# Degrees from the row sum of the loaded adjacency minus a fetched diagonal, in place of a masked copy

## The chip, the cores and the metric

The kernel runs on one core of a Trainium2 chip. The metric is the device time of one execution in microseconds (us), the median of several runs. The engines named below are TensorE (PE; PEld is its weight load), VectorE (DVE), ScalarE (ACT), GpSimd (POOL) and SyncE (SP), whose queue issues most DMAs.

## The reference, cut to what matters

128 graphs of 128 nodes with 128 features pass through four graph layers, each with a residual and a layer norm: a hyperbolic aggregation, a gated recurrent unit that runs five times over the edges, a normalised aggregation, and a convolution with its own layer norm. The third layer is the one that the change touches:

```python
diag = jnp.diagonal(adj_hat, axis1=-2, axis2=-1)
d = adj_hat.sum(axis=-1) - diag
d_inv_sqrt = jnp.power(d, -0.5)
dad = d_inv_sqrt[:, :, None] * adj_hat * d_inv_sqrt[:, None, :]
h = jnp.einsum('bnd,od->bno', x, W) + b
return jnp.einsum('bnm,bmo->bno', dad, h)
```

Here `adj_hat` is the input adjacency, 128x128 per graph, in float32. Each node needs one degree `d`: the sum of its row without the element on the diagonal.

## The kernel before, in words

The 128 graphs are cut into NB = 8 batches of 16; a batch has G = 4 groups of C = 4 graphs, and a group is one tile of 128 partitions by 512 values. The recurrent unit needs S = L*G = 20 slots per batch: slot t works on group t % 4 in step t // 4. Each slot runs the same skeleton on every engine: PE computes the gates into PSUM (lines 998 to 1070), ACT applies sigmoid and tanh (L580 for r_s, L626, L651 for c_s), DVE combines (L778, L782, L788, L792), and POOL computes the difference d_s (L444) and the low half of the new state hs_st (L526). The low and high halves go through a transposing DMA on SP (L379) and come back as matmul operands some slots later.

The work of the other layers is laid into these slots. It is written by hand: `due(b, t, FIRST, ahead)` yields group g at slot FIRST + g of a batch, and the constants PRE_* and POST_* at the top say where each step lies. PRE steps prepare the next batch while the current one is in its recurrent slots; POST steps finish the batch before. All engines walk over b = -1 to 9 and t = 0 to 19 in the same order, in program order within an engine, and are tied together by counting semaphores. Iteration b = -1 has only PRE steps and the set-up of the weights; iterations 0 to 6 prepare batches 1 to 7; iteration 7 has no PRE step.

The steps around the change are these. SP loads the adjacency of batch b + 2 in slots 16 to 19 (L348, called at L401) into `adj_in`, 256 KB per group. In slots 9 to 12 (PRE_OFF) POOL multiplies a group of `adj_in` with `offdiag`, a 128x128 tile of ones with zeros on the diagonal, into one of two `adj_off` buffers (L448). In slots 10 to 13 (PRE_DEG) DVE, ahead of its recurrent work of that slot, waits for that product and reduces it along the row into 4 columns of `degree` (L773). In slots 13 to 16 POOL takes the power of -1/2 of it (L532); DVE copies both to the POST buffers in slot 8 of the next batch (L872). PE turns the same `adj_in` tile in slots 10 to 13 (L1074), and ACT copies the result (L643). From slot 10 on POOL makes x_tan (L493), and PE uses it a slot later (L1059). POOL builds `ident` and `offdiag` at the start (L425 to L436); CONSTS counts the constants that others wait for.

Of the kernel before, what the change touches and what calls it, by code (L numbers as in the profile page):

```python
# [23 lines left out]
ALU = mybir.AluOpType  # L24
# [3 lines left out]
P = 128  # L28
# [85 lines left out]
def build(nc, x, adj, nodemask, weight, w_ih, w_hh, b_ih, b_hh, w2, b2, w_rel, b_rel, w_root, gamma, beta, out):  # L114
# [5 lines left out]
    with ExitStack() as ctx:  # L120
        def sb(name, shape, dt=F32):
            return ctx.enter_context(nc.sbuf_tensor(name, shape, dt))
# [12 lines left out]
        offdiag = sb("offdiag", [P, P])  # L135
# [30 lines left out]
        adj_off = sb("adj_off", [P, 2, C, P])  # L166
# [67 lines left out]
        mask_in = sem("mask_in")  # L234
        out_stored = sems("out_stored", G)
        names = """sumsq_done adj_off_done degree_done adjT_ps adjT_ready art_step art_ln_done dinv_pre_done
# [9 lines left out]
        (sumsq_done, adj_off_done, degree_done, adjT_ps, adjT_ready, art_step, art_ln_done, dinv_pre_done,  # L246
# [57 lines left out]
        def graphs(row):  # L304

            return row[:, :].unsqueeze(1).broadcast_to([P, C, P])

# [14 lines left out]
        CONSTS = 10  # L322
# [18 lines left out]
        def _(sp):  # L341
# [23 lines left out]
            ]  # L365
            for (dst, src), s in zip(loads, s_w[3:]):
                sp.dma_start(dst, src, allow_slow_non_contiguous=True).then_inc(s, 16)

# [4 lines left out]
            def slot(b, t):  # L373
                for m, u in earlier(b, t, 1):
                    if u < SN:
                        split, = counts(SN * m + u + 1)
                        ge(sp, s_set_act, SET_MASK)
                        ge(sp, hl_ready, split)
                        sp.dma_start_transpose(n_st[:, u % G].rearrange("p s c d -> p (s c) d"),  # L379
                                               hs_st[:, u % G].rearrange("p s w -> p (s w)")).then_inc(n_turned[u % G], 16)  # L380
                if t == 5 and live(b):
                    at, read = counts(b * BG, G * b)
                    ge(sp, s_set_act, SET_MASK)
                    ge(sp, v2_done, read)
                    sp.dma_start(mask_post[:, :], maskT[:, bass.ds(at, BG)]).then_inc(mask_in, 16)
                    for g in range(G):
                        x1_there, = counts(G * b + g + 1)
                        ge(sp, x1_ready, x1_there)
                        sp.dma_start(x1_post[:, g], x1_pre[:, g]).then_inc(x1_post_in[g], 16)
# [34 lines left out]
        def _(pool):  # L424
            pool.memset(ident[:, :], 0.0).then_inc(s_const, 1)  # L425
            pool.memset(offdiag[:, :], 1.0).then_inc(s_const, 1)
# [5 lines left out]
            pool.wait_ge(s_const, CONSTS - 2)  # L432
            for tile, fill in ((ident, 1.0), (offdiag, 0.0)):
                pool.affine_select(out=tile[:, :], in_=tile[:, :], compare_op=ALU.not_equal, fill=fill, base=0,
                                   pattern=[[-1, P]], channel_multiplier=1).then_inc(s_const, 1)
            pool.wait_ge(s_const, CONSTS)  # L436

            def slot(b, t):
# [6 lines left out]
                for p, g in due(b, t, PRE_OFF, 1):  # L445
                    ge(pool, adj_loaded[g], 16 * (p + 1))
                    ge(pool, degree_done, G * p + g - 1)
                    pool.tensor_tensor(adj_off[:, g % 2], adj_in[:, g], graphs(offdiag), ALU.mult)\  # L448
                        .then_inc(adj_off_done, 1)
# [211 lines left out]
        def _(dve):  # L661
# [79 lines left out]
            def slot(b, t):  # L741
# [27 lines left out]
                for p, g in due(b, t, PRE_DEG, 1):  # L769
                    if g == 0:  # L770
                        ge(dve, deg_moved, p)
                    ge(dve, adj_off_done, G * p + g + 1)
                    dve.tensor_reduce(degree[:, C * g:C * g + C], adj_off[:, g % 2], AX.X, ALU.add)\  # L773
                        .then_inc(degree_done, 1)
# [344 lines left out]
```

## Time and profile before

| | us |
|---|---|
| median of 3 runs | 1073.83 (1072.92 to 1073.98) |
| profiled execution, its own time | 1072.79 |
| its span, first to last instruction | 1071.1 |
| PE / DVE / ACT / POOL busy | 967.8 / 858.5 / 877.7 / 786.2 |

Granted TensorE clock over the span: 0.971 of full speed. In the profile an instruction is named by its line in kernel.py; a row of the timeline gives its start, its duration, engine, line, operation and tiles (out<-in), and in brackets the idle time of the engine before it and what ended that. "Busy" does not say what sets the time: the recurrent slots have different lengths, and what ends last differs from slot to slot. The steady iterations repeat to about 0.02 us, one every 122.8 us, so one of them stands for the others; the rows below are from iteration 1 (169 to 292 us) unless they say otherwise.

### The profile page before, as it was taken

How to read it: one execution, taken by the hardware profiler on the slowest of the kernel's cores; microseconds unless marked ns; L12 is line 12 of the kernel's file. 1: busy time of each engine (PE TensorE's matmuls, PEld its weight loads, DVE VectorE, ACT ScalarE, POOL GpSimd, SP SyncE). 2: the span in 40 equal slices, each digit the busy share in tenths (PEclk: the TensorE clock that was granted, in tenths of full speed). 3: DMA queues.
4: the chain of work that ended last, by engine and by line, in shares of the span. 5: the costliest groups of instructions: out<-in, count | busy, mean ns of one | idle time of the engine just before them, and what ended most of it. 6: DMA issues, size and time to landing. Idle time of an engine off the chain costs nothing.

```text
span 1071.1 us, 20957 instructions
## 1 busy us (share of the span) xinstructions
PE 967.8 (90%) x6252; PEld 608.0 (57%) x6252; DVE 858.5 (80%) x2742; ACT 877.7 (82%) x1993; POOL 786.2 (73%) x1070
## 2 busy tenths in 40 slices
PE   3588999999899999999899999999899998999965
PEld 1444545576556755566455755666455764666455
DVE  2656688978988889878988889879889789868665
ACT  3687889888998789888898889987898888976643
POOL 2566797958886897958978698858978688865462
PEclk9679999999999999999999999999999999999968
DMA  5054333324633345234533345233553242234201
GB/s 120 11 118 98 91 80 90 90 51 98 129 51 80 80 92 120 62 74 100 110 69 80 70 101 127 41 88 92 100 97 81 56 103 50 50 78 101 59 1 40
DMA packets 233536, 86.44 MB, mean 81 GB/s; under 512 B 173905, under 2 KB 225233, under 8 KB 233425
## 3 DMA queue, kind: packets, MB, share of 16 engines
q1 hardware_dynamic: 231968, 84.38, 35.9%
q8 instruction: 52, 0.85, 0.4%
q10 hardware_dynamic: 1456, 0.72, 0.3%
q14 instruction: 60, 0.48, 0.2%
HBM read 17.90 MB, written 8.39 MB: 25 GB/s over the span
## 4 chain that ended last, share of the span: by engine, by line
PE 40%; POOL 20%; DVE 19%; issue 9%; ACT 8%; DMA 2%; SPq 1%; DVEq 0%; POOLq 0%; ACTq 0%
POOL hs_st L526 5%; POOL d_s L444 5%; DVE res L848 3%; PE p_b L1020 3%; PE p_b L1021 3%; PE p_a L1042 3%; DVE h_st L792 3%; DVE p_z L788 3%; PE p_agg L984 3%; POOL deg_pre L532 3%; PE p_a L897 3%; PE p_n L963 3%; DVE st L725 2%; PE p_r L967 2%; PE p_r L964 2%
## 5 line engine op out<-in xcount | busy, mean ns | idle before, releaser
L526 POOL TENSOR_TENSOR hs_st<-h_st,hs_st 128x512 f16<-128x512 f32 x128 | 149.4, 1167 | 163.3 <-ACT hs_st L631 163.3
L778 DVE SCALAR_TENSOR_TENSOR p_n<-p_n,bias_hn,r_s 128x512 f32<-128x512 f32 x160 | 120.9, 756 | 118.6 <-ACT r_s L580 118.5
L444 POOL TENSOR_TENSOR d_s<-h_st,c_s 128x512 f32<-128x512 f32 x128 | 162.5, 1270 | 31.0 <-ACT c_s L651 30.9
L580 ACT ACTIVATE r_s<-p_r,bias_rz,down 128x512 f32<-128x512 f32 x160 | 124.8, 780 | 6.5 <-PE p_r L967 6.3
L626 ACT ACTIVATE p_z<-p_z,bias_rz,down 128x512 f32<-128x512 f32 x160 | 119.6, 748 | 11.3 <-PE p_z L967 9.9
L651 ACT ACTIVATE c_s<-p_n,bi,down 128x512 f32<-128x512 f32 x160 | 123.8, 774 | 0.3 <-PE p_n L967 0.3
L631 ACT ACTIVATE hs_st<-h_st 128x512 f16<-128x512 f32 x128 | 80.1, 626 | 48.6 <-DVE h_st L792 48.5
L788 DVE TENSOR_TENSOR p_z<-p_z,d_s 128x512 f32<-128x512 f32 x160 | 110.5, 691 | 6.0 <-POOL d_s L444 4.8
L792 DVE TENSOR_TENSOR h_st<-p_z,c_s 128x512 f32<-128x512 f32 x160 | 110.7, 692 | 5.5
L782 DVE TENSOR_TENSOR agg_lo<-p_agg,agg_hi 128x512 f16<-128x512 f32 x160 | 109.2, 683 | 4.2 <-ACT agg_hi L587 2.0
L573 ACT ACTIVATE res<-res,ln 128x128 f32<-128x128 f32 x256 | 105.4, 493 | 8.6 <-POOL ln L488 4.9
L587 ACT ACTIVATE agg_hi<-p_agg 128x512 f16<-128x512 f32 x160 | 96.3, 602 | 17.0 <-PE p_agg L984 16.8
L963 PE MATMUL p_n<-agg_hi,v_hi 128*128 128x512 f16 x160 | 61.3, 383 | 31.6 <-DVE p_n L778 31.1
L984 PEld LDWEIGHTS p_agg<-linked,n_st 128*128 128x128 f16 x1024 | 67.5, 98 | 35.8 <-DMA n_st<-hs_st 6.8
L984 PE MATMUL p_agg<-linked,n_st 128*128 128x128 f16 x1024 | 78.1, 219 | 4.3 <-DMA n_st<-hs_st 4.3
L963 PE MATMUL p_r<-agg_hi,v_hi 128*128 128x512 f16 x160 | 60.9, 381 | 0.0
L964 PE MATMUL p_r<-agg_hi,v_lo 128*128 128x512 f16 x160 | 60.9, 380 | 0.0
L967 PE MATMUL p_r<-agg_lo,v_hi 128*128 128x512 f16 x160 | 60.7, 379 | 0.0
L963 PE MATMUL p_z<-agg_hi,v_hi 128*128 128x512 f16 x160 | 60.6, 379 | 0.0
L964 PE MATMUL p_z<-agg_hi,v_lo 128*128 128x512 f16 x160 | 60.6, 379 | 0.0
L967 PE MATMUL p_z<-agg_lo,v_hi 128*128 128x512 f16 x160 | 60.6, 379 | 0.0
L964 PE MATMUL p_n<-agg_hi,v_lo 128*128 128x512 f16 x160 | 60.6, 379 | 0.0
(206 smaller groups left out, 2906.7 us busy)
## 6 DMA issues: line engine op xcount, KB each, us to landing
x_in<-in_x_dram SPq DMA_DIRECT2D x32, 256.0 KB, 3.5
adj_in<-in_adj_dram SPq DMA_DIRECT2D x32, 256.0 KB, 2.9
x_post<-x_pre SPq DMA_DIRECT2D x32, 256.0 KB, 2.5
adjT_post<-adjT_pre SPq DMA_DIRECT2D x32, 256.0 KB, 2.6
out_dram<-v SPq DMA_DIRECT2D x32, 256.0 KB, 2.5
n_st<-hs_st SPq DMA_TRANSPOSE x128, 3.1
hs_first<-n_first SPq DMA_TRANSPOSE x32, 3.7
res<-in_L_gnn_weight_dram ACTq DMA_DIRECT2D x1, 320.0 KB, 5.5
```

Source lines behind the costliest of these rows:

```text
L444: pool.tensor_tensor(d_s[:, u % 2], h_old[:, u % G], c_s[:, u % 2], ALU.subtract).then_inc(d_ready, 1)
L526: pool.tensor_tensor(hs_st[:, u % G, 1], h_st[:, u % G], hs_st[:, u % G, 0], ALU.subtract)\
L580: act.activation(r_s[:, t % 2], p_r[:, :], ACT.Sigmoid, bias=bias_rz[:, 0:1], scale=down[:, 0:1])\
L626: act.activation(p_zg[t % 2][:, :], p_zg[t % 2][:, :], ACT.Sigmoid, bias=bias_rz[:, 1:2], scale=down[:, 1:2]).then_inc(z_ready, 1)
L651: act.activation(c_s[:, u % 2], p_n[u % 2][:, :], ACT.Tanh, bias=bi[:, 2:3], scale=down[:, 2:3])\
L778: dve.scalar_tensor_tensor(out=p_n[t % 2][:, :], in0=p_n[t % 2][:, :], scalar=bias_hn[:, 0:1], in1=r_s[:, t % 2], op0=ALU.add, op1=ALU.mul ...
L788: dve.tensor_tensor(p_zg[u % 2][:, :], p_zg[u % 2][:, :], d_s[:, u % 2], ALU.mult).then_inc(zd_done, 1)
L792: dve.tensor_tensor(h_st[:, u % G], p_zg[u % 2][:, :], c_s[:, u % 2], ALU.add).then_inc(h_done, 1)
L963: pe.matmul(bank[:, :], hi, xh, start=start, stop=False, skip_group_check=onto)
L964: pe.matmul(bank[:, :], lo, xh, start=False, stop=False, skip_group_check=onto)
L967: return pe.matmul(bank[:, :], hi, xl, start=False, stop=stop, skip_group_check=onto)
L984: last = pe.matmul(p_agg[:, P * c:P * c + P], n_old[:, g, part, c], linked[:, g, P * c:P * c + P], start=(part == 0), stop=(part == 1))
```

## The change

`offdiag`, `adj_off`, the semaphore `adj_off_done` and the masked multiplication on POOL are taken out. DVE reduces `adj_in` itself into a new tile `row_sum`, then waits for its own result and for `diag`, and subtracts `diag` from `row_sum` into `degree`. `diag` holds 16 graphs by 128 nodes and is filled by a DMA of single elements, one for batch 0 after the weight loads, and then one in slot 19 of each iteration for the batch after next, once the degrees of the next batch have been computed. The diff, cut to its core:

```diff
-        adj_off = sb("adj_off", [P, 2, C, P])
+        diag = sb("diag", [P, BG])
+        row_sum = sb("row_sum", [P, BG])
...
+            def load_diag(at):
+                src = adj[bass.ds(at, BG), :, :].rearrange("c i j -> c (i j)")[:, 0:P * P:P + 1].rearrange("c i -> i c")
+                sp.dma_start(diag[:, :], src, allow_slow_non_contiguous=True).then_inc(diag_in, 16)
+
             for (dst, src), s in zip(loads, s_w[3:]):
                 sp.dma_start(dst, src, allow_slow_non_contiguous=True).then_inc(s, 16)
+
+            load_diag(0)
...
+                if t == S - 1 and live(b + 2):
+                    at, read = counts((b + 2) * BG, G * (b + 2))
+                    ge(sp, degree_done, read)
+                    load_diag(at)
...
-            pool.memset(offdiag[:, :], 1.0).then_inc(s_const, 1)
...
-                for p, g in due(b, t, PRE_OFF, 1):
-                    ge(pool, adj_loaded[g], 16 * (p + 1))
-                    ge(pool, degree_done, G * p + g - 1)
-                    pool.tensor_tensor(adj_off[:, g % 2], adj_in[:, g], graphs(offdiag), ALU.mult)\
-                        .then_inc(adj_off_done, 1)
...
-                    ge(dve, adj_off_done, G * p + g + 1)
-                    dve.tensor_reduce(degree[:, C * g:C * g + C], adj_off[:, g % 2], AX.X, ALU.add)\
-                        .then_inc(degree_done, 1)
+                    ge(dve, adj_loaded[g], 16 * (p + 1))
+                    dve.tensor_reduce(row_sum[:, C * g:C * g + C], adj_in[:, g], AX.X, ALU.add)\
+                        .then_inc(row_sum_done, 1)
+                    ge(dve, row_sum_done, G * p + g + 1)
+                    ge(dve, diag_in, 16 * (p + 1))
+                    dve.tensor_tensor(degree[:, C * g:C * g + C], row_sum[:, C * g:C * g + C],
+                                      diag[:, C * g:C * g + C], ALU.subtract).then_inc(degree_done, 1)
```

## Rows read from the trace of the kernel before

**Rows 1.** The page, busy time, share of the span and instructions of each engine.

```profile
PE 967.8 (90%) x6252; PEld 608.0 (57%) x6252; DVE 858.5 (80%) x2742; ACT 877.7 (82%) x1993; POOL 786.2 (73%) x1070
```

**Rows 2.** Busy time by stretch: stretch, length, engines, clock, DMA; slots 8-13, then 16.

```profile
core 0: us, PE busy (x) PEld busy (x) DVE busy (x) ACT busy (x) POOL busy (x), PEclk, DMA share, GB/s
219.33:259.35 40.02, 40.02 (x281) 28.15 (x281) 33.12 (x100) 34.08 (x71) 29.04 (x30) 1.00 0.35 80
270.91:276.89 5.98, 4.67 (x30) 2.50 (x29) 5.27 (x20) 4.82 (x11) 5.90 (x9) 1.00 0.40 88
```

**Rows 3.** Line 448 by itself, then its first and last piece on the chain.

```profile
L448 POOL TENSOR_TENSOR adj_off<-adj_in,offdiag x32: 1260/1272/1283, 12.1 to 863.5; 128x512 f32<-128x512 f32 x32
...
249.36 1.27 POOL adj_off L448
...
863.46 1.27 POOL adj_off L448
```

**Rows 4.** Timeline of DVE, slots 10 to 12.

```profile
234.18 0.65 DVE L773 TENSOR_REDUCE deg_pre<-adj_off 128x4 f32<-128x512 f32 x1
...
240.81 0.65 DVE L773 TENSOR_REDUCE deg_pre<-adj_off 128x4 f32<-128x512 f32 x1
241.38 0.75 DVE L778 SCALAR_TENSOR_TENSOR p_n<-p_n,bias_hn,r_s 128x512 f32<-128x512 f32 x1
...
247.59 0.65 DVE L773 TENSOR_REDUCE deg_pre<-adj_off 128x4 f32<-128x512 f32 x1
248.87 0.76 DVE L778 SCALAR_TENSOR_TENSOR p_n<-p_n,bias_hn,r_s 128x512 f32<-128x512 f32 x1 [0.62 <-ACT r_s L580]
...
251.04 0.69 DVE L792 TENSOR_TENSOR h_st<-p_z,c_s 128x512 f32<-128x512 f32 x1
```

**Rows 5.** Timeline of POOL in the same slots, the d_s instructions.

```profile
233.70 1.27 POOL L444 TENSOR_TENSOR d_s<-h_st,c_s 128x512 f32<-128x512 f32 x1
...
240.64 1.27 POOL L444 TENSOR_TENSOR d_s<-h_st,c_s 128x512 f32<-128x512 f32 x1
...
248.14 1.27 POOL L444 TENSOR_TENSOR d_s<-h_st,c_s 128x512 f32<-128x512 f32 x1
```

**Rows 6.** Timeline of PE and ACT: who uses what DVE made.

```profile
245.40 0.38 PE L963 MATMUL p_n<-agg_hi,v_hi 128*128 128x512 f16 x1
...
251.06 0.38 PE L963 MATMUL p_n<-agg_hi,v_hi 128*128 128x512 f16 x1
...
251.94 0.62 ACT L631 ACTIVATE hs_st<-h_st 128x512 f16<-128x512 f32 x1
...
254.74 0.60 ACT L587 ACTIVATE agg_hi<-p_agg 128x512 f16<-128x512 f32 x1 [0.32 <-PE p_agg L984]
```

**Rows 7.** Line 878 by itself; timeline: small DVE instructions and POOL beside them.

```profile
L878 DVE SCALAR_TENSOR_TENSOR ln<-deg_post,mv x32: 161/660/1069, 192.8 to 1042.1; 128x4 f32<-128x4 f32 x32
...
179.86 1.16 POOL L526 TENSOR_TENSOR hs_st<-h_st,hs_st 128x512 f16<-128x512 f32 x1 [2.15 <-ACT hs_st L631]
180.17 0.87 DVE L859 TENSOR_SCALAR art<-sumsq 128x4 f32<-128x4 f32 x1
...
198.99 1.27 POOL L444 TENSOR_TENSOR d_s<-h_st,c_s 128x512 f32<-128x512 f32 x1
199.22 1.07 DVE L878 SCALAR_TENSOR_TENSOR ln<-deg_post,mv 128x4 f32<-128x4 f32 x1
```

**Rows 8.** The page on DMA (first and last row); timeline of SP and PEld between.

```profile
q1 hardware_dynamic: 231968, 84.38, 35.9%
...
8.30 0.77 SPq L367 DMA_DIRECT2D bi<-in_L_gnn_b_ih_dram  x1
...
166.95 1.24 SPq L394 DMA_TRANSPOSE hs_first<-n_first  x1
...
177.26 0.10 PEld L963 LDWEIGHTS p_r<-hs_first,u_hi 128*128 128x128 f16 x1
...
hs_first<-n_first SPq DMA_TRANSPOSE x32, 3.7
```

**Rows 9.** Timeline of POOL at the start of the kernel.

```profile
32.73 1.04 POOL L493 TENSOR_TENSOR x_tan<-x_in,tan_scale 128x512 f32<-128x512 f32 x1 [18.15 <-DVE tan_scale L738]
```

More of the change, by code:

```diff
@@ L134, in build @@
         ident = sb("ident", [P, P])
-        offdiag = sb("offdiag", [P, P])
         half16 = sb("half16", [P, 2, BG])
@@ L234, in build @@
         mask_in = sem("mask_in")
+        diag_in = sem("diag_in")
         out_stored = sems("out_stored", G)
-        names = """sumsq_done adj_off_done degree_done adjT_ps adjT_ready art_step art_ln_done dinv_pre_done
+        names = """sumsq_done row_sum_done degree_done adjT_ps adjT_ready art_step art_ln_done dinv_pre_done
             deg_moved x_tan_ready sup_ps sup_ready sup_sq_done ball_step v1_done st1_done mv1_ready x1_ready
@@ L245, in build @@
             ln1_ready ln2_ready ln3_ready ln3_back ln4_ready""".split()
-        (sumsq_done, adj_off_done, degree_done, adjT_ps, adjT_ready, art_step, art_ln_done, dinv_pre_done,
+        (sumsq_done, row_sum_done, degree_done, adjT_ps, adjT_ready, art_step, art_ln_done, dinv_pre_done,
          deg_moved, x_tan_ready, sup_ps, sup_ready, sup_sq_done, ball_step, v1_done, st1_done, mv1_ready, x1_ready,
@@ L302, in run @@
                     slot(b, t)
-        def graphs(row):
-            return row[:, :].unsqueeze(1).broadcast_to([P, C, P])
         def columns(small, g):
@@ L321, in build @@
         EPS_C, EPS_4_C, MINUS_C = 0, 1, 2
-        CONSTS = 10
+        CONSTS = 8
         LN3_SUM, LN3_ROOT, LN3_NORM, LN3_BACK = 4, 5, 6, 7
@@ L431, in _ @@
                 pool.memset(consts16[:, k], value).then_inc(s_const, 1)
[L432 to L435, printed above, removed]
+            pool.wait_ge(s_const, CONSTS - 1)
+            pool.affine_select(out=ident[:, :], in_=ident[:, :], compare_op=ALU.not_equal, fill=1.0, base=0,
+                               pattern=[[-1, P]], channel_multiplier=1).then_inc(s_const, 1)
             pool.wait_ge(s_const, CONSTS)
```

## The prediction

> **What bounds the kernel now.** I read the page first. PE is busy 90% of the span, but ACT, DVE and POOL are busy 82, 80 and 73% [rows 1], so no engine is the bound everywhere and the share alone settles nothing; the question is which engine ends last in slots 9 to 13, where the change acts. The busy time by stretch answers that. Over slots 8 to 13, 40.02 us, PE is busy for 40.02 us at full clock, while DVE is busy 33.12, ACT 34.08 and POOL 29.04 us [rows 2]. The reader is to see that PE has no hole there at all, and every other engine has several us of slack. It is otherwise further on: in slot 16 PE is busy 4.67 of 5.98 us and POOL 5.90 [rows 2]. There POOL and DVE set the pace. The change takes nothing out of that stretch.
>
> The chain of waits seems to say something else. It has `adj_off` L448 on it once per steady iteration, in slot 12, first at 249.36 us and last at 863.46 us; I count six such pieces of 1.27 us [rows 3]. But a chain names one path where two are equally tight. In slot 12 the POOL path and PE's unbroken row of matmuls run side by side, and taking an instruction out of one leaves the other. So I go by the stretch, and keep the chain as a rival.
>
> **What is removed.** 32 POOL instructions of 1.27 us, 40.7 us of POOL [rows 3]. The four of each iteration lie in slots 9 to 12, where PE never waits [rows 2]; what POOL makes there (d_s, x_tan, the low half of the state) arrives before PE, ACT or DVE asks for it. I cost it at 0. The cover is PE's own work; if PE were faster in that stretch, the removal could be worth up to the rival's price below. Two instructions that built `offdiag` go from the start of the kernel; POOL later sits idle for 18.15 us there, waiting for tan_scale [rows 9], so 0 again.
>
> **What is added on DVE.** The reduction has the same size and reads another tile: 0.65 us as before [rows 4], no change. It no longer waits for POOL, but for a load that landed a batch earlier. Behind it comes a subtract of 128x4, 28 times in the recurrent iterations and 4 times at the start. A small DVE instruction runs in 0.16 us when nothing is in its way (the least of L878, [rows 7]), and it must wait for the reduction to end: L778 now starts 0.57 us after L773 starts, while the reduction is still draining [rows 4]. With the subtract I reckon 0.65 + 0.05 + 0.16 = 0.86 us, that is 0.29 more. The 0.05 for the semaphore is my estimate; it matters little.
>
> That is the price without company. The trace has a worse one. L878, just as small and with two inputs in SBUF, takes 161 ns at least, 660 at the median and 1069 at most [rows 7]. At 199.22 us it starts while POOL's d_s is running (198.99, 1.27 us), and it ends 0.03 us after d_s ends: 199.22 + 1.07 = 200.29 against 200.26 [rows 7]. So such an instruction is held until POOL's large one has finished. The subtract has the same shape, two inputs in SBUF, and DVE reaches it just when POOL runs d_s. Going through iteration 1 (the other five steady ones are alike):
> - Slot 10: the subtract is ready at 234.18 + 0.70 = 234.88; d_s ends at 234.97 [rows 4, 5]. Held 0.1, so L778 and all behind it on DVE move by 0.29 + about 0.05 = 0.3 us.
> - Slot 11: L773 moves to 241.1, the subtract is ready at 241.8 and held until d_s ends at 240.64 + 1.27 = 241.91 [rows 5]. L778 starts near 241.95 and not at 241.38: 0.6 late, and ends at 242.7. PE takes its result at 245.40 [rows 6]: 2.7 us to spare.
> - Slot 12: L773 at 248.2, ready 248.9, held until 248.14 + 1.27 = 249.41 [rows 5]. L778 starts at 249.45 and not 248.87, its earlier wait of 0.62 for r_s being eaten up; it ends at 250.2, and PE asks at 251.06 [rows 6]: 0.85 to spare. L792 moves by some 0.4 from 251.04 [rows 4], its result is there at 252.1, and ACT wanted it at 251.94 [rows 6]: ACT is 0.2 late. ACT then waits 0.32 us for PE at L587 anyway [rows 6], so it has caught up within the slot.
> - Slot 13: what is left is under 0.4 us, and L778 waits there for r_s as in slot 12, for longer. Nothing reaches slot 14.
>
> Sum for the iteration: PE is held for 0.0 us. In iteration 0, without POST work, DVE has more slack still.
>
> The Trainium skill states this holding as a rule, and it speaks against the change: the page "SBUF — State Buffer", section "Who interferes with whom", says that a DVE instruction with two SBUF inputs contends with a GpSimd instruction that reads SBUF, and that the later one blocks fully. The trace agrees with 1.07 in place of 0.16 us [rows 7]. By the page too the sum stays 0, as long as only one POOL instruction is waited out.
>
> **What is added on SP and the DMA queues.** One DMA per batch of 16 x 128 = 2048 single elements; the trace has none of that size. Issue: the load of `bi`, 384 single elements, holds the queue 0.77 us [rows 8]; in proportion 4.1 us is the upper end, 0.77 the lower, and I take 3, nearer to the proportion. In slot 19 SP would issue it just ahead of the hs_first transpose that now goes out at 166.95 us and lands 3.7 us later, at 170.65; PE loads the result at 177.26 [rows 8]: 6.6 us of slack. Transfer: the queue moved 231968 packets in 35.9% of 16 x 1071.1 us, 26.5 ns a packet on average [rows 8], and 2048 of these on 16 engines are 3.4 us. That average is of packets mostly 256 bytes or more, so it is an upper end; the lower one is near 0. Even the two upper ends run one after the other, 4.1 + 3.4 = 7.5 us, would overrun the slack by only 0.9 us, 6 us over seven batches; at my values (3 us, most of the transfer under it) nothing is late. The new wait for the degrees is met six slots earlier. Behind it on SP stand the hs_first transposes and the adjacency load, which isn't read for half a batch.
>
> A page has a far worse price. "DMA: Bandwidth & Descriptors" in the Trainium skill gives, under "Measured (HBM→SBUF, 128 partitions, SWDGE, issued from GpSimd)", about 10.5 ns for each packet of a 64-packet transfer, all engines together; an estimate by that figure is 21 us for 2048, and the transposes behind it would be late by some 15 us a batch. The row speaks against it: 26.5 ns on each of 16 engines is 1.7 ns together, for larger packets [rows 8].
>
> At the start the DMA for batch 0 is the last of SP's list and is read after 33 us; it hides. The sum is 0 against the profiled execution's own 1072.79 us (span 1071.1), which lies 1.0 below the median of the runs, 1073.83. I forecast the median unchanged, **1073.8 us**.
>
> **The rivals.**
> - *Faster, the chain is right.* The six pieces of L448 on it are real: 6 x 1.27 = 7.6 us, giving 1066.2. For it: the chain. Against it: PE without a hole in 40.02 us [rows 2]. Chance 0.07.
> - *Slower, held by two POOL instructions.* With `adj_off` gone, x_tan follows d_s at once. If DVE loses the moment in between, the subtract also waits for x_tan, 1.04 us [rows 9]. In slot 12 L778 would then start near 250.45 and end at 251.2, past PE's 251.06, and ACT's copy L631 would come 1.2 us late; ACT's slack of 0.3 leaves 0.9 us per iteration, 5.4 us for six: 1079.2. It decides as soon as DVE is held past 250.3 in slot 12. Against it: L859 was held by L526 from 180.17 and ended at 181.04, 0.02 us after L526, with another large POOL instruction right behind [rows 7]. DVE got in between. Chance 0.14.
> - *Slower, DVE's lag stays.* If the 0.6 us of slot 12 isn't absorbed, six times 0.6 is 3.6 us: 1077.4. Against it are the waits for r_s and PE's lead. Chance 0.09.
> - *Slower, the element DMA.* It passes the slack of 6.6 us in slot 19. It decides from there, and each us beyond costs up to 7 us. At twice the two upper ends, 15 us, it is 8.4 x 7 = 59 us: 1133. Chance 0.04.
> - *It does not do what it says:* POOL's time stays because the subtracts hold POOL's next instruction in turn. A 0.16 us subtract can cost POOL 5 us in all at most, where it has slack; the time stays as forecast, so it has no number of its own.
>
> **How the numbers follow.** Unchanged has 0.66. Slower has 0.14 + 0.09 + 0.04 = 0.27, faster 0.07. About 0.2%, 2.1 us, is what a measurement of this kernel can tell from no change. The range reaches up to the rival of 1079.2 and down by little more than the spread of the runs: 1071.5 to 1079.5. Left out are 0.07 and 0.04.
>
> **What would show it.** L448 gone from POOL, POOL's busy time near 746 us; DVE's subtract with durations between 0.16 and 1.2 us, ending with POOL's d_s; L778 in slot 12 about 0.6 us later against PE's row of matmuls; PE still without a hole in slots 8 to 13, and the steady iteration still 122.8 us. PE waiting for DVE in slots 11 to 13, or for hs_first in slots 0 to 3, would make the forecast wrong on the slow side; a shorter slot 12 on the fast side.

## The result and the profile after

| | before | after |
|---|---|---|
| median of nine runs each, us | 1073.67 | 1076.82 |
| from, to, us | 1072.51 to 1074.06 | 1076.14 to 1078.51 |
| profiled execution, own time and span, us | 1072.79, 1071.1 | 1077.0, 1075.2 |

The ratio is 1.0034, with an interval of 1.0024 to 1.0044: the changed kernel is slower by some 3 us, more than a measurement of this kernel leaves open. The forecast was no change.

The page of after, busy time (beside it [rows 1]):

```profile
PE 970.5 (90%) x6252; PEld 609.0 (57%) x6252; DVE 874.4 (81%) x2774; ACT 877.6 (82%) x1993; POOL 748.3 (70%) x1036
```

POOL has lost 37.9 us, as the change says, and the time went up. DVE has gained 15.9 us. The durations of the 32 subtractions come to 13.3 us, and those of an old line, L759, have gone from 5.2 to 10.9; some of both runs beside other instructions. The subtractions (one line by itself: least, median and most ns):

```profile
L777 DVE TENSOR_TENSOR deg_pre<-row_sum,diag x32: 161/222/911, 34.0 to 873.9; 128x4 f32<-128x4 f32 x32
```

I cut each execution at the starts of ACT's r_s (L580), which come once per slot, and at every twentieth for an iteration. The six steady iterations of before take 122.79 to 122.84 us. Those of after take 123.27 to 123.30, except for iteration 1 (123.65) and iteration 5 (124.28). The sum over the six is 4.17 us longer. The rest of the two spans is no part of it: the first r_s comes 1.85 us later in after, iteration 0 is 0.41 shorter and what follows iteration 6 is 1.5 shorter. The first r_s came anywhere from 63.8 to 68.1 us in the runs below, whatever the kernel.

Within the steady iteration the 0.45 us have a place. Slot 12 is 0.07 longer, slot 13 0.27 (5.97 to 5.98 in place of 5.71) and slot 14 0.11. Timelines of DVE and POOL of after, iteration 1, slots 12 and 13 (start, duration, engine, line, operation, out<-in; in brackets the wait before it):

```profile
250.02 0.85 DVE L777 TENSOR_TENSOR deg_pre<-row_sum,diag 128x4 f32<-128x4 f32 x1
250.80 0.75 DVE L782 SCALAR_TENSOR_TENSOR p_n<-p_n,bias_hn,r_s 128x512 f32<-128x512 f32 x1
...
254.40 1.13 DVE L759 TENSOR_SCALAR ball<-sup_sq 128x4 f32<-128x4 f32 x1
255.45 0.67 DVE L773 TENSOR_REDUCE row_sum<-adj_in 128x4 f32<-128x512 f32 x1
256.15 0.60 DVE L777 TENSOR_TENSOR deg_pre<-row_sum,diag 128x4 f32<-128x4 f32 x1
256.68 0.75 DVE L782 SCALAR_TENSOR_TENSOR p_n<-p_n,bias_hn,r_s 128x512 f32<-128x512 f32 x1
...
258.65 0.69 DVE L796 TENSOR_TENSOR h_st<-p_z,c_s 128x512 f32<-128x512 f32 x1
```

```profile
249.59 1.27 POOL L449 TENSOR_TENSOR d_s<-h_st,c_s 128x512 f32<-128x512 f32 x1
...
254.20 1.30 POOL L526 TENSOR_TENSOR hs_st<-h_st,hs_st 128x512 f16<-128x512 f32 x1 [1.11 <-ACT hs_st L631]
255.47 1.27 POOL L449 TENSOR_TENSOR d_s<-h_st,c_s 128x512 f32<-128x512 f32 x1
```

In slot 12 the subtraction is held by d_s, 0.85 us, and ends with it (250.87), as worked out. But then DVE is 0.28 us late, and L759, an old small instruction that the change doesn't touch, starts 0.20 us behind POOL's hs_st and takes 1.13 us. In before it started 0.17 us ahead of hs_st, and DVE then stood idle for 1.11 us:

```profile
252.67 0.17 DVE L759 TENSOR_SCALAR ball<-sup_sq 128x4 f32<-128x4 f32 x1
252.74 0.68 DVE L773 TENSOR_REDUCE deg_pre<-adj_off 128x4 f32<-128x512 f32 x1
254.53 0.76 DVE L778 SCALAR_TENSOR_TENSOR p_n<-p_n,bias_hn,r_s 128x512 f32<-128x512 f32 x1 [1.11 <-ACT r_s L580]
```
```profile
252.84 1.16 POOL L526 TENSOR_TENSOR hs_st<-h_st,hs_st 128x512 f16<-128x512 f32 x1
```

So the reduction of slot 13 starts more than a us late, its subtraction falls under the next d_s and takes 0.60, and the two together are more than the idle time of 1.11 us: L782 starts 1.5 us behind r_s and not 0.89, and h_st leaves 3.48 us behind r_s and not 3.06. ACT takes the lateness over (timelines of ACT, after and then before, the copy of h_st in slot 13):

```profile
259.38 0.63 ACT L631 ACTIVATE hs_st<-h_st 128x512 f16<-128x512 f32 x1 [0.25 <-DVE h_st L796]
```
```profile
257.60 0.62 ACT L631 ACTIVATE hs_st<-h_st 128x512 f16<-128x512 f32 x1
```

Before, ACT didn't wait there. After, it waits 0.25 us in a slot that is 0.27 longer. Slots are cut here at ACT's r_s, so these lengths are ACT's, and PE's row of matmuls tells another story. In neither kernel has it a gap in slots 8 to 14, but for iteration 5 of after: no matmul of these slots starts more than 0.26 us behind the one before. And from the p_agg of slot 13 to that of slot 14 it is 5.66 us in both. What changes is ACT's place beside it. In slot 15 of iteration 2, r_s starts 0.44 us ahead of PE's p_agg in before and level with it in after, and it is there that PE stops, for DVE's p_n. PE, before and then after, slot 15 of iteration 2:

```profile
389.31 0.38 PE L967 MATMUL p_z<-agg_lo,v_hi 128*128 128x512 f16 x1
389.60 0.39 PE L963 MATMUL p_n<-agg_hi,v_hi 128*128 128x512 f16 x1
```
```profile
391.57 0.38 PE L971 MATMUL p_z<-agg_lo,v_hi 128*128 128x512 f16 x1
392.33 0.39 PE L967 MATMUL p_n<-agg_hi,v_hi 128*128 128x512 f16 x1 [0.38 <-DVE p_n L782]
```

Matmuls in a row start 0.22 us apart; here it is 0.29 us in before and 0.76 in after, 0.47 more, against the 0.45 us of the iteration. It is 0.75 to 0.81 in all six iterations of e15, in five of e4 and in four of after; it is 0.28 to 0.31 in all six of before, e3 and e13 and in four of e9, and 0.33 to 0.36 in five of e8. PE's full row hid the lateness of ACT and DVE for two slots, and it came out where PE has to wait for DVE again.

### The profile page after: what moved, and what is told of

It is laid out like the page before. It is cut to its first block, busy times and chain, and to the rows that moved or that the text cites. A ratio compares the mean times of both kernels' runs of the same rounds, so it can differ in the third digit from the quotient of the medians.

```text
span 1075.2 us, 20964 instructions
## 1 busy us (share of the span) xinstructions
PE 970.5 (90%) x6252; PEld 609.0 (57%) x6252; DVE 874.4 (81%) x2774; ACT 877.6 (82%) x1993; POOL 748.3 (70%) x1036
## 4 chain that ended last, share of the span: by engine, by line
DVE 31%; PE 22%; POOL 17%; ACT 16%; issue 11%; DMA 1%; SPq 1%; DVEq 0%; POOLq 0%; ACTq 0%
POOL d_s L449 4%; DVE p_z L792 4%; POOL hs_st L526 4%; DVE st L725 4%; DVE h_st L796 3%; DVE agg_lo L786 3%; DVE res L852 3%; DVE p_n L782 3%; POOL deg_pre L532 3%; ACT c_s L651 2%; POOL ball L514 2%; ACT r_s L580 2%; ACT res L573 2%; DVE v L828 2%; PE p_a L901 2%
## 5 line engine op out<-in xcount | busy, mean ns | idle before, releaser
L782 DVE SCALAR_TENSOR_TENSOR p_n<-p_n,bias_hn,r_s 128x512 f32<-128x512 f32 x160 | 120.8, 755 | 106.9 <-ACT r_s L580 106.9
L580 ACT ACTIVATE r_s<-p_r,bias_rz,down 128x512 f32<-128x512 f32 x160 | 124.8, 780 | 6.5 <-PE p_r L971 6.3
L967 PEld LDWEIGHTS p_n<-agg_hi,v_hi 128*128 128x128 f16 x160 | 15.5, 97 | 80.4 <-DVE p_n L782 70.1
```

Of the source, the lines that this page charges most:

```text
L580: act.activation(r_s[:, t % 2], p_r[:, :], ACT.Sigmoid, bias=bias_rz[:, 0:1], scale=down[:, 0:1])\
L782: dve.scalar_tensor_tensor(out=p_n[t % 2][:, :], in0=p_n[t % 2][:, :], scalar=bias_hn[:, 0:1], in1=r_s[:, t % 2], op0=ALU.add, op1=ALU.mul ...
L967: pe.matmul(bank[:, :], hi, xh, start=start, stop=False, skip_group_check=onto)
```

## The experiments

The iteration lengths are those of iterations 1 to 6 of each profiled execution. Each median stands beside that of before on the same chip. Iteration 0, where it isn't named, is between 0.4 us shorter and 1.3 longer than in before; what is longer lies mostly in slot 0 and was not followed.

| run | median | before | ratio (interval) | iterations 1 to 6 |
|---|---|---|---|---|
| after | 1076.82 | 1073.67 | 1.0034 (1.0024 to 1.0044) | 123.65, 123.27, 123.28, 123.30, 124.28, 123.29 |
| e1_no_sub | 1076.94 | 1073.30 | 1.0032 (1.0020 to 1.0044) | 122.80 to 122.89; iteration 0 +2.9 |
| e2_pool_sub | 1084.83 | 1073.30 | 1.0104 (1.0089 to 1.0118) | 123.78, 122.82, 126.22, 123.81, 122.80, 126.20; iteration 0 +3.3 |
| e3_pair_reduce | 1075.47 | 1073.30 | 1.0020 (1.0011 to 1.0030) | 122.79 to 122.87; iteration 2 124.28 |
| e4_mask_back | 1081.16 | 1073.30 | 1.0071 (1.0057 to 1.0086) | 123.26, 123.63, 123.27, 123.28, 126.69, 124.25 |
| e5_before_dma | 1076.42 | 1073.37 | 1.0032 (1.0020 to 1.0044) | 122.79 to 122.89; iteration 0 +3.0 |
| e9_max_reduce | 1073.33 | 1073.37 | 1.0006 (0.9993 to 1.0020) | 122.80 to 122.83; 1 and 5 123.16, 123.69 |
| e10_nudge_long | 1096.76 | 1073.37 | 1.0218 (1.0199 to 1.0238) | 126.31, 126.31, 125.40, 3 x 126.32; iteration 0 +4.4 |
| e11_nudge_short | 1073.96 | 1073.37 | 1.0008 (0.9997 to 1.0020) | 122.80 to 122.90; iteration 3 124.38 |
| e12_before_pad7 | 1081.00 | 1073.09 | 1.0071 (1.0059 to 1.0083) | 123.80, 122.80, 126.24, 122.89, 122.80, 122.79; iteration 0 +3.0 |
| e13_dma_pad8 | 1073.12 | 1073.09 | 1.0000 (0.9991 to 1.0009) | 122.80 to 122.82; iteration 0 -0.1 |
| e8_late_sub | 1073.21 | 1073.09 | 1.0004 (0.9995 to 1.0012) | 122.85 to 122.87; iteration 1 123.21 |
| e14_clamp_pair | 1075.26 | 1073.09 | 1.0011 (1.0002 to 1.0021) | 122.80 to 122.82; 4 and 5 123.02, 123.67 |
| e15_after_pad56 | 1076.03 | 1073.14 | 1.0025 (1.0015 to 1.0035) | 123.26 to 123.30 |
| e16_late_sub_pad56 | 1073.89 | 1073.14 | 1.0006 (0.9997 to 1.0014) | 122.85 to 122.87 |

### First round: which part of the change costs the time

**e1_no_sub**, after without the subtraction; the transfer and its wait stay.

```diff
-                    dve.tensor_reduce(row_sum[...], adj_in[:, g], AX.X, ALU.add).then_inc(row_sum_done, 1)
-                    ge(dve, row_sum_done, G * p + g + 1)
                     ge(dve, diag_in, 16 * (p + 1))
-                    dve.tensor_tensor(degree[...], row_sum[...], diag[...], ALU.subtract).then_inc(degree_done, 1)
+                    dve.tensor_reduce(degree[...], adj_in[:, g], AX.X, ALU.add).then_inc(degree_done, 1)
```

> The change without its subtract: DVE reduces the loaded adjacency straight into the degrees, which so keep their diagonal (that part of the computation is left out); the element DMA and its wait stay. The theory of the held subtract (a subtract that waits for POOL's d_s pushes DVE's later small instructions into POOL's next ones) and the plain theory (the subtract and its wait cost DVE time) both expect the steady iteration back at 122.8 us, from 123.3 with the change, and the median near 1074. The theory that giving up POOL's masked copy is what hurts (its next instructions come earlier and meet DVE's small ones) expects 123.2 us and about 1076.5; the theory of the element DMA expects that too.

**e2_pool_sub**, the subtraction on POOL, one slot later.

```diff
-                    dve.tensor_tensor(degree[...], row_sum[...], diag[...], ALU.subtract).then_inc(degree_done, 1)
...
+                for p, g in due(b, t, PRE_DEG + 1, 1):
...
+                    pool.tensor_tensor(degree[...], row_sum[...], diag[...], ALU.subtract).then_inc(degree_done, 1)
```

> The change with the subtract on POOL, one slot after the reduction, ahead of its wait for the high half of the state; DVE only reduces. Held subtract and plain theory: 122.8 us per steady iteration, median near 1074, as POOL waits several times longer there than the 0.2 us of such an instruction. Masked copy theory: 123.2 us, about 1076.5.

**e3_pair_reduce**, a reduction over pairs, row sum beside a column of zeros, in place of the subtraction. The diagonal stays in the degrees, as in e1.

```diff
-                    dve.tensor_tensor(degree[...], row_sum[...], diag[...], ALU.subtract).then_inc(degree_done, 1)
+                    dve.tensor_reduce(degree[...], pair[:, C * g:C * g + C], AX.X, ALU.add).then_inc(degree_done, 1)
```

> The subtract is replaced by a small reduction on DVE with one input: it adds a column of zeros to the row sum (the diagonal is not taken off), after the same two waits and just as long. Held subtract: such a reduction is not held by POOL, so its longest duration stays under 0.25 us, the steady iteration is within 0.1 us of 122.8 and the median near 1074. Plain theory: the extra instruction and its wait are what costs, so 123.2 us and about 1076.5, as with the subtract.

**e4_mask_back**, after with POOL's masked copy put back, its result unused.

```diff
+                for p, g in due(b, t, PRE_OFF, 1):
+                    pool.tensor_tensor(adj_off[:, g % 2], adj_in[:, g], graphs(offdiag), ALU.mult).then_inc(adj_off_done, 1)
```

> The change with POOL's masked copy put back in its old place, its result read by nobody; the subtract stays. Held subtract and plain theory: nothing is gained, the steady iteration stays at 123.2 to 123.4 us, median 1076 to 1078. Masked copy theory: POOL's low half of the state comes 0.1 to 0.3 us later again in slot 12, DVE's line 759 is no longer held by it, and the steady iteration falls to 122.9 us, median near 1074.5.

The steady iteration answered at once: without the subtraction, with it on POOL, and with a small reduction in its place it is back at 122.8 us. The stand-in of e3 is as long as a subtraction that nobody holds, so it is the hold of the subtraction and not its work (e3, one line by itself):

```profile
L780 DVE TENSOR_REDUCE deg_pre<-pair x32: 160/161/163, 34.4 to 872.1; 128x4 f32<-128x8 f32 x32
```

With the masked copy back (e4) the iteration stays at 123.27, with the same 0.60 us subtraction in slot 13, so the absence of the copy isn't needed for the loss. It does move POOL, though. In before hs_st starts 4.86 us behind the r_s of slot 12; in e1, e2 and e3, without the copy ahead of it, 4.65 us. L759 starts at 4.68 in all four, so in these three it falls under hs_st too. Timelines of DVE and POOL of e1_no_sub, slot 12 of iteration 1:

```profile
253.96 1.15 DVE L759 TENSOR_SCALAR ball<-sup_sq 128x4 f32<-128x4 f32 x1
```
```profile
253.92 1.16 POOL L526 TENSOR_TENSOR hs_st<-h_st,hs_st 128x512 f16<-128x512 f32 x1 [1.00 <-ACT hs_st L631]
```

And the iteration of e1 is still that of before. The hold of L759 alone costs nothing: the idle time of 1.11 us takes it up.

The medians said something else. e1 takes as long as after though its six iterations are those of before, which none of the recorded theories had; e3 is 1.5 us over what was expected, with one long iteration; e2 and e4 take longer than after. In e1 the excess is all in slots 17 to 19 of iteration 0, in e2 nearly all in the same slots of iterations 0, 3 and 6, in e4 mostly in those of iteration 5. The next round was about that.

### Second round: the held pair in slot 13, and the edge in slot 17

**e5_before_dma**, before with the transfer of the diagonal and a wait for it, the result unused.

```diff
+                if t == S - 1 and live(b + 2):
+                    at, read = counts((b + 2) * BG, G * (b + 2))
+                    ge(sp, degree_done, read)
+                    load_diag(at)
...
                     ge(dve, adj_off_done, G * p + g + 1)
+                    ge(dve, diag_in, 16 * (p + 1))
```

> The kernel before, with the element transfer of the diagonal issued for each batch and waited for by the reduction, but not used; masked copy and everything else as before. Theory (the transfer is hidden; what the change costs is DVE's held instructions): iteration 122.8 us, slot 13 5.71 us, median 1073 to 1074.5. Rival (the element transfer and what it delays in SP's queue cost the time): iteration 123.2 or more and a median near 1077, with TensorE waiting for a transposed half of hs_st.

Both theories missed this: the iteration is 122.8, and yet the median is 3 us up. Slots 17 to 19 of iteration 0 are again 3.4 us longer (slot 4 is 0.4 shorter). Timelines of DVE and POOL of e5_before_dma there:

```profile
154.65 0.38 DVE L334 BATCH_NORM_AGGREGATE mv<-st 128x2 f32<-128x6 f32 x4 [0.48 <-DVE st L737]
...
155.25 0.17 DVE L762 RECIPROCAL ball<-ball 128x4 f32<-128x4 f32 x1
155.53 1.14 DVE L766 SCALAR_TENSOR_TENSOR ball<-ball 128x4 f32<-128x4 f32 x1
...
159.19 1.62 DVE L853 SCALAR_TENSOR_TENSOR v<-v,ball,x_in 128x128 f32<-128x128 f32 x2
```
```profile
155.40 1.26 POOL L456 TENSOR_TENSOR d_s<-h_st,c_s 128x512 f32<-128x512 f32 x1
...
159.33 1.33 POOL L456 TENSOR_TENSOR d_s<-h_st,c_s 128x512 f32<-128x512 f32 x1
```

and the same place in before:

```profile
154.24 0.38 DVE L332 BATCH_NORM_AGGREGATE mv<-st 128x2 f32<-128x6 f32 x4
...
154.84 0.17 DVE L750 RECIPROCAL ball<-ball 128x4 f32<-128x4 f32 x1
155.12 0.16 DVE L754 SCALAR_TENSOR_TENSOR ball<-ball 128x4 f32<-128x4 f32 x1
```
```profile
155.34 1.27 POOL L444 TENSOR_TENSOR d_s<-h_st,c_s 128x512 f32<-128x512 f32 x1
```

The aggregation starts 0.35 us late (0.48 us behind L737, where the other iterations have 0.13). That alone turns the order of L754 (L766 in e5) and d_s around; in before L754 goes ahead by 0.22 us in all seven iterations. Once behind, it is held 1.14 us, the next instructions with two SBUF inputs meet d_s and n_first in turn, and 0.35 us have become 3.4. The next two runs test this.

**e10_nudge_long** and **e11_nudge_short**, before with one added reduction of a constant on DVE in slot 17.

```diff
+                    if g == G - 1:
+                        ge(dve, s_const, CONSTS)
+                        dve.tensor_reduce(nudge[:, 0:2], ident[:, :].unsqueeze(1).broadcast_to([P, 2, P]), AX.X, ALU.add)
                     ge(dve, ball_norm, G * p + g + 1)
```
(the short one reduces `ident[:, 0:32]`).

> The kernel before, with one added reduction of a constant tile (2 x 128 columns, some 0.35 us, result unused) on DVE ahead of the last group's line 750 (slot 17 of each iteration but the last). In the trace of before, line 754 begins there 0.22 us ahead of POOL's d_s in all seven iterations. Theory of the edge: the 0.35 us takes line 754 into d_s, it is held about 1.2 us, and the following instructions meet d_s and n_first in turn: 2.5 to 3.5 us per iteration, 7 times, so 1091 to 1098. Rival (the work alone): 7 x 0.35 = 2.5 us, 1076. A second rival (only line 754 is held, and the rest takes up the delay): 7 x 1.1 = 7.7 us, 1081.

> The kernel before, with one added reduction of 32 columns of a constant tile (some 0.1 us, result unused) on DVE at the same place. Theory of the edge: 0.1 us is under the 0.22 us by which line 754 goes ahead of d_s, so nothing is held: 0 to 7 x 0.1 us, 1073.5 to 1074.5, iteration 122.8 to 122.9. Rival (any added instruction there costs what the long one costs): the same as the long one within 1 us.

The long one took 0.41 us (it overlaps its neighbours by some 0.1) and cost 23.4 us, inside the expected 1091 to 1098, with +3.4 us in slots 17 to 19 of six iterations of seven. The short one took 0.18 us, about twice what I had reckoned, still within the 0.22, and cost nothing that can be told (0.6 us, with no change inside the interval). Timelines of DVE and POOL of e10_nudge_long, iteration 1:

```profile
283.42 0.41 DVE L752 TENSOR_REDUCE nudge<-ident 128x2 f32<-128x256 f32 x1
...
284.03 1.17 DVE L758 SCALAR_TENSOR_TENSOR ball<-ball 128x4 f32<-128x4 f32 x1
```
```profile
283.92 1.26 POOL L445 TENSOR_TENSOR d_s<-h_st,c_s 128x512 f32<-128x512 f32 x1
```

**e9_max_reduce**, after with L759 in a form that POOL doesn't hold; it leaves out the clamp.

```diff
-                    dve.tensor_scalar(ball[:, 0, part], sup_sq[:, part], TINY_SQ, None, ALU.max).then_inc(ball_max, 1)
+                    dve.tensor_reduce(ball[:, 0, part], sup_sq[:, part].unsqueeze(2), AX.X, ALU.max).then_inc(ball_max, 1)
```

> The kernel after, with line 759 (the maximum of sup_sq with a tiny constant) written as a reduction over one element, a form that was not held in any trace so far; the clamp is left out, so a zero vector would divide by zero. The subtraction stays. Theory (in slot 13 the subtraction's delay of slot 12 pushes line 759 under POOL's hs_st, which costs 0.27 us there and 0.11 in slot 14): line 759's stand-in takes under 0.25 us at 254.4, the reduction begins some 0.8 us sooner, slot 13 goes back to 5.7 to 5.8 us, the iteration to 122.8 to 122.95, median 1074 to 1075. Rival (the subtractions' own holds and work cost the 0.45 us): the iteration stays at 123.27 and the median at 1076.8. A third: the subtraction, now earlier, falls to d_s (255.47) with its whole length, is held 1.2 us, and slot 13 grows to over 6.0 us.

It did what the theory of slot 13 said. Timeline of DVE of e9_max_reduce, POOL's hs_st running from 253.48 to 254.78:

```profile
253.68 0.15 DVE L759 TENSOR_REDUCE ball<-sup_sq 128x4 f32<-128x4 f32 x1
253.75 0.68 DVE L773 TENSOR_REDUCE row_sum<-adj_in 128x4 f32<-128x512 f32 x1
254.46 0.34 DVE L777 TENSOR_TENSOR deg_pre<-row_sum,diag 128x4 f32<-128x4 f32 x1
255.33 0.76 DVE L782 SCALAR_TENSOR_TENSOR p_n<-p_n,bias_hn,r_s 128x512 f32<-128x512 f32 x1 [0.53 <-ACT r_s L580]
```

L759's stand-in runs under hs_st unhindered, the subtraction stays in, and the iteration is 122.8 us. The subtractions' holds of slots 10 to 12 are all still there and cost nothing, as forecast.

### Third round: where the 0.35 us come from

Looking through all traces for DVE instructions that begin late with nothing to wait for, I found them at fixed places of DVE's program: numbers 63 + 128 k from zero, in order of start and with waits counted. The sixteen traces have 54 instructions that begin over 0.15 us later, counted from the end of the one before or of their wait, than their line does at the median; 50 stand at such a number and 4 right behind one. There are 27 such places in a program, so most of them show nothing. e1 and e5 have programs of the same length and the same late starts, at numbers 319, 575, 703 and so on. Before has 319 on a wait behind L750, after on an instruction of slot 16; both are harmless. The delay is up to 0.35 us.

**e12_before_pad7** and **e13_dma_pad8**: before, and e5, with seven and eight memsets at the head of DVE's program.

```diff
+            for i in range(7):
+                dve.memset(pads[:, i:i + 1], 0.0)
```

> The kernel before, with seven memsets of one column each at the head of DVE's program, where DVE waits for data anyway; nothing else. In all traces so far, DVE's instructions number 63 + 128 k (in order of start, waits counted) begin up to 0.35 us late where DVE isn't already waiting for something else. The seven shift these places: to the first of line 332's four instructions in slot 17 of iteration 0 (just as in the runs without the subtraction and with the element transfer alone), and to line 754 in slot 17 of iteration 3 and slot 15 of iteration 1. Theory (the place in the stream decides where a late start falls, and a late start in slot 17 puts line 754 under d_s): iteration 0 gains 3.4 us in slots 17 to 19, iteration 3 some 1.5 to 3.4, all others stay at 122.8; median 1076.5 to 1080.5. Rival (the late starts come from something else, such as the transfers): 1073.3, iteration 0 as before.

> The kernel before with the element transfer alone (as in the run of that name), with eight memsets of one column each at the head of DVE's program. They move the places 63 + 128 k away from all instructions of slots 15 to 18 that have no slack. Theory (the transfer costs nothing, its 3 us came from one late start in iteration 0): iteration 0 loses the 3.4 us of slots 17 to 19, every iteration is 122.8, median 1073 to 1074. Rival (the element transfer costs the 3 us): it stays at 1076.4.

Both fell where the rule put them. Seven memsets, each of one column, at a point where DVE waits anyway make the kernel before 7.9 us slower (0.5 over the expected band): +3.4 us in slots 17 to 19 of iteration 0, +3.4 in those of iteration 3, and 0.9 in slots 15 and 16 of iteration 1 that I had not put into the sum (the iteration that was to stay at 122.8 is 123.80). Eight of them take the whole 3 us from e5. So the transfer of the diagonal costs nothing. Timeline of DVE of e12_before_pad7, slot 17 of iterations 0 and 3:

```profile
155.25 0.38 DVE L333 BATCH_NORM_AGGREGATE mv<-st 128x2 f32<-128x6 f32 x4 [0.48 <-DVE st L728]
...
156.14 1.15 DVE L757 SCALAR_TENSOR_TENSOR ball<-ball 128x4 f32<-128x4 f32 x1
...
528.98 1.16 DVE L757 SCALAR_TENSOR_TENSOR ball<-ball 128x4 f32<-128x4 f32 x1 [0.46 <-DVE ball L753]
```

**e8_late_sub**, after with the subtraction behind h_st in DVE's slot.

```diff
-                    dve.tensor_tensor(degree[...], row_sum[...], diag[...], ALU.subtract).then_inc(degree_done, 1)
...
                     dve.tensor_tensor(h_st[:, u % G], p_zg[u % 2][:, :], c_s[:, u % 2], ALU.add).then_inc(h_done, 1)
+                for p, g in due(b, t, PRE_DEG, 1):
+                    dve.tensor_tensor(degree[...], row_sum[...], diag[...], ALU.subtract).then_inc(degree_done, 1)
```

> The kernel after, with the subtraction moved in DVE's order of its slot from ahead of p_n (line 782) to behind h_st (line 796), where POOL has no large instruction running. Theory: the subtraction takes under 0.25 us in every slot, line 759 begins ahead of hs_st again and takes 0.17, slot 13 is back at 5.7 us, the iteration at 122.8 to 122.9; median 1073 to 1075 by where the late starts fall. Rival (any subtraction in slot 12 or 13 is held by a POOL instruction, wherever it stands): iteration over 123.2 and 1077.

**e14_clamp_pair**, after with L759 as a reduction over pairs that keeps the clamp. (It also waits for the constants at the head of DVE's program.)

```diff
-                    dve.tensor_scalar(ball[:, 0, part], sup_sq[:, part], TINY_SQ, None, ALU.max).then_inc(ball_max, 1)
+                    dve.tensor_reduce(ball[:, 0, part], sq_pair[:, part], AX.X, ALU.max).then_inc(ball_max, 1)
```

> The kernel after, with line 759 as a maximum reduction over pairs (the sum of squares beside a column that holds the constant), so that the clamp is kept; it computes all that the reference does. Theory: as with the reduction over one element: line 759's stand-in is not held (under 0.25 us), iteration 122.8 to 122.95 in place of 123.27, median 1072.5 to 1074.5. Rival: the pairs, read at a stride from two tiles' worth of memory, are held as the scalar form was: 123.27 and 1076.8.

Both bring the iteration back. e14's median of 1075.26 is 0.8 us over what I expected, though its ratio is only 1.0011; its profile has late starts in iterations 4 and 5. e8 holds a correction. I expected L759 ahead of hs_st again, and it isn't, as hs_st comes early without the masked copy, the same as in e1 (timeline of DVE of e8_late_sub, slots 12 and 13 of iteration 2; hs_st starts at 376.76):

```profile
375.77 0.15 DVE L796 TENSOR_TENSOR deg_pre<-row_sum,diag 128x4 f32<-128x4 f32 x1
...
376.87 1.12 DVE L759 TENSOR_SCALAR ball<-sup_sq 128x4 f32<-128x4 f32 x1
...
378.65 0.76 DVE L778 SCALAR_TENSOR_TENSOR p_n<-p_n,bias_hn,r_s 128x512 f32<-128x512 f32 x1
```

L759 is held 1.12 us and costs nothing, as L778 starts 0.88 us behind r_s here and 0.89 in before. It takes both, L759 under hs_st and then a subtraction under d_s, to get past the slack of DVE in slot 13; taking away either is enough (e9 the first; e1, e3 and e8 the second). What puts L759 under hs_st is either part of the change: the masked copy taken out (e1, e3, e8) or the subtraction held in slot 12 (e4).

### Fourth round: the rest of after

**e15_after_pad56** and **e16_late_sub_pad56**: after, and e8, with 56 memsets at the head (`range(56)` in the diff above).

> The kernel after, with 56 memsets of one column each at the head of DVE's program, which move the places 63 + 128 k off the two where the profile of after shows an iteration above its usual 123.27 us (slot 14 of iteration 1, slots 11 and 12 of iteration 5). Theory (after's 3.4 us are 6 x 0.45 for the held pair of slot 13, and the rest late starts of DVE at these places): iterations 1 to 6 all between 123.2 and 123.5, start-up unchanged, median 1075.2 to 1076 instead of 1076.8. Rival (the two long iterations come from another cause): iterations 1 and 5 stay at 123.65 and 124.28, median 1076.8.

> The kernel with the subtraction behind h_st, and the same 56 memsets. Theory: iterations 1 to 6 at 122.8 to 122.9 without the 0.37 us of iteration 1, median 1072.5 to 1073.2: level with the kernel before or a few tenths under it, since nothing on the path has become shorter. Rival: with DVE's late starts placed well, POOL's 4.7 us less per batch do show, and the median falls below 1071.5.

In e15 all six iterations are between 123.26 and 123.30. The 0.4 and 1.0 us of iterations 1 and 5 of after were late starts. But the start-up, expected unchanged, is not: iteration 0 of e15 is 1.35 us longer than that of after, so that the spans of the two profiled executions are within 0.1 us of each other. Why it is longer was not followed. Slot 12 of iteration 5, from r_s to r_s (timelines of ACT of after, then of e15_after_pad56):

```profile
742.93 0.78 ACT L580 ACTIVATE r_s<-p_r,bias_rz,down 128x512 f32<-128x512 f32 x1
749.66 0.78 ACT L580 ACTIVATE r_s<-p_r,bias_rz,down 128x512 f32<-128x512 f32 x1
```
```profile
743.07 0.78 ACT L581 ACTIVATE r_s<-p_r,bias_rz,down 128x512 f32<-128x512 f32 x1
748.79 0.78 ACT L581 ACTIVATE r_s<-p_r,bias_rz,down 128x512 f32<-128x512 f32 x1
```

The median is 1076.03, at the edge of the expectation, and the ratio times 1073.14 gives 2.7 us over before, which agrees with 6 x 0.45. e16 has neither cause and is level with before (interval 0.9997 to 1.0014, the median 0.7 above the expected band). No version was found that beats it: with everything placed well, POOL's 37.9 us less buy nothing.

## Why the prediction was wrong

- *The removal is worth 0*: right in size. e4, with the copy back, has the iteration of after, and e8 and e16, without it, are level with before. The chain of waits named a path that could be had for nothing. But the removal was taken to change nothing else, and it moves hs_st 0.21 us ahead, which is enough to catch L759 (e1).
- *PE without a hole in slots 8 to 13*: right, and it was still so after. The mistake was to take a full row on PE as cover for all that DVE and ACT lose beside it. They lost 0.45 us against that row, and PE paid in slot 15, outside the stretch that was looked at. The sum's "PE is held for 0.0 us" measured 0.47.
- *The element DMA*: right in the end, wrong in its size. I took an issue of 3 us, in proportion to `bi`'s. It is 0.51 us, less than the 0.77 for `bi`'s 384 elements, and the transfer lands 3.2 to 5.3 us after its issue. Only the transpose behind it is issued more slowly (2.5 to 3.2 us in the steady iterations and 4.3 in iteration 0, where [rows 8] has 1.24), which its slack covers. e13 shows the price as 0. One line of after by itself, then the timeline of SP:

```profile
L365 SPq DMA_DIRECT2D diag<-in_adj_dram x8: 434/505/507, 14.2 to 786.1; - x8
...
DMA to landing us min/median/max: 3.2/4.0/5.3
```
```profile
169.42 2.47 SPq L401 DMA_TRANSPOSE hs_first<-n_first  x1
```

- *Slots 10 to 12*: right to about 0.1 us. The lateness of L782 was to be 0.3, 0.6 and 0.58 us, and is 0.20, 0.47 and 0.48. The hold by d_s ends with d_s. ACT didn't catch up wholly within slot 12: 0.07 us is left.
- *Slot 13, "What is left is under 0.4 us, and L778 waits there for r_s as in slot 12 ... Nothing reaches slot 14"*: **the step that failed.** The few tenths were carried forward as a plain shift that any idle time absorbs. They went into a row of instructions where the order against POOL matters: L759 had passed hs_st by 0.17 us. Then L759 took 1.0 us more and the slot's own subtraction 0.60, for which the sum had no term, against 1.11 us of idle time. I looked at the two queues only where the new instruction stands. Yet [rows 7] had a one-input instruction, L859, held by the same hs_st line for 0.87 us; I read from it that DVE gets in between two POOL instructions, and not that L759, the same form beside the same POOL instruction, could be caught. What it costs, 0.27 us in slot 13 and 0.18 around it, is 2.7 us for six iterations. The 0.11 of slot 14 goes round by POOL: ACT's late copy makes hs_st late, hs_st makes d_s late, and DVE waits for that d_s (0.31 us in iteration 2).
- *The rival "DVE's lag stays"* (1077.4, six times 0.6, chance 0.09) came nearest in size; its mechanism, the lag of slot 12 passed on as it is, is not what happens. None of the rivals named an old instruction that changes sides.
- *Late starts of DVE by place in its program*: not in the prediction at all. They add 1.4 us to iterations 1 to 6 of after and 7.9 us to e12. e2 is 11.5 us over before and loses it in the same slots; there nothing was tried apart, so that all of it is late starts is not shown.

The Trainium skill bears on the failed step. "SBUF — State Buffer", section "Who interferes with whom", lists tensor_scalar among the operations that can take the port pair shared with GpSimd, and says that tensor_reduce never contends on trn2. The traces agree: the 128x4 maximum takes 1.13 us as a scalar operation under hs_st and 0.15 as a reduction (e9). I had used that section for the added instruction alone.

## What to carry to other kernels

A delay of DVE or POOL by some tenths is not absorbed by idle time until one has listed, for the whole stretch behind it, every instruction that goes just ahead of a large one on the other engine, with its margin: here 0.17 us ahead of slot 13 decide over a hold of 1.0 us, and 0.22 us in slot 17 over a loss of 3.4 us. An instruction taken off an engine counts as such a shift too, since the ones behind it come sooner. And slack has to be followed past the stretch where the bounding engine is full, to the place where it next waits. Where such an instruction is small, write it in a form that the other engine doesn't hold (a reduction), or put it behind a dependency that keeps it clear. And before a difference of a few us is put down to an edit, compare the iterations one by one: where one alone is long, shift the program by a few idle instructions and see whether it moves.

## What the runs showed of the hardware that I had not expected

- DVE instructions at the numbers 63 + 128 k of its program can start up to 0.35 us late, by their number and not by what they are: 0.48 us between L728 and L333 in e12 in place of 0.13, at number 319, where seven memsets had put it; at number 319 in e1 and e5 too. The page has a queue that may belong to it (after, DMA queues: packets, MB, share):

```profile
q14 instruction: 58, 0.48, 0.1%
```

  These are packets of 8192 bytes for the most part, and in e5 one goes out 0.3 us behind number 191 and 0.7 behind 319, 575 and 703, but 1.2 behind 447 and 3.5 behind 831. 128 instructions of 64 bytes, the width that "Vector Engine (DVE) Microarchitecture Reference" in the Trainium skill gives in its section "Instruction fetch and dispatch (NX sequencer)", are 8192 bytes. That DVE fetches its next piece of program there is inferred from this. The packets go out behind the late start, so they aren't what it waited for, and the cause stays open; only the places and the cost were tried.
- A small DVE instruction that starts while POOL runs one of 128x512 is held or not by its form (0.25 us of the POOL instruction or more still to run). In eight of the traces every 128x4 TENSOR_TENSOR, SCALAR_TENSOR_TENSOR or TENSOR_SCALAR, the last with one SBUF input, took at least 0.29 us there and up to 1.26, and in the seven traces looked at for it all held ones ended 0.02 to 0.03 us after the POOL instruction, whatever followed it. A TENSOR_REDUCE of 128x4 took 0.15 us under hs_st (e9) and a RECIPROCAL of one input 0.17. Timelines of DVE and POOL of after:

```profile
260.28 0.17 DVE L750 RECIPROCAL ball<-ball 128x4 f32<-128x4 f32 x1
```
```profile
260.08 1.29 POOL L526 TENSOR_TENSOR hs_st<-h_st,hs_st 128x512 f16<-128x512 f32 x1 [1.39 <-ACT hs_st L631]
```

- Four of 128x128 with two inputs took 3.06 us in place of some 1.1 where d_s and then n_first ran beside them (e2_pool_sub, timeline of DVE):

```profile
532.51 3.06 DVE L846 SCALAR_TENSOR_TENSOR v<-v,ball,x_in 128x128 f32<-128x128 f32 x4
```

- A late start of 0.35 us in slot 17 becomes 3.4 us. The engines fall back into step by slot 0 of the next iteration, so the loss is paid once and doesn't grow.
